# Loading a weight tensor in runs of two rows instead of one

### What is the reference?

```python
# x (512, 512, 64)  W1 (64, 128, 512)  W2 (64, 512, 128), all float32
h = einsum('bdc,cid->bci', x, W1) + b1
h = (h - m1) * (g1 * rsqrt(v1 + EPS)) + be1
h = relu(h)
y = einsum('bci,cdi->bcd', h, W2) + b2
y = (y - m2) * (g2 * rsqrt(v2 + EPS)) + be2
out = sigmoid(transpose(y, (0, 2, 1)))
```

### Which lines change?

A lot of W2 was one DMA: partition `d` got row `d` of each of eight channels, in runs of one row of 128 floats (512 bytes). It is now two DMAs. Partition `2 d + two` holds rows `2 d` and `2 d + 1` of channel `2 pair + two`, for four pairs, in runs of two rows (1 KB); one DMA fills the even partitions, the other the odd ones. The transposes are unchanged, so their results stand in another order; ScalarE's copy puts channels together again, with a channel's even rows ahead of its odd ones, and VectorE's eviction reads the products in that order. The scales of W2 get the same order by one more VectorE copy (256 elements), made once.

```diff
-        scale1, shift1, scale2 = prm1[1], prm1[0], prm2[1]
+        scale1, shift1, scale2 = prm1[1], prm1[0], prm2[3]
...
-        lot_uses = {lot: homes[:n + 1].count(homes[n]) for n, lot in enumerate(all_lots)}
+        lot_dmas = [2 if phase == 1 else 1 for _, phase, _, _ in all_lots]
+        lot_uses = {lot: sum(dmas for home, dmas in zip(homes[:n + 1], lot_dmas) if home == homes[n])
+                    for n, lot in enumerate(all_lots)}
...
-                src = (W1[c, :, bass.ts(j, P)].rearrange("c i d -> i c d") if phase == 0 else
-                       W2[c, bass.ts(j, P), :].rearrange("c d i -> d c i"))
-                sp.dma_start(raw[home][:, :, :], src).then_inc(raw_loaded[home], 16)
+                if phase == 0:
+                    sp.dma_start(raw[home][:, :, :], W1[c, :, bass.ts(j, P)].rearrange("c i d -> i c d")
+                                 ).then_inc(raw_loaded[home], 16)
+                else:
+
+                    rows = W2[c, bass.ts(j, P), :].rearrange("(pair two) (d r) i -> two d pair (r i)", two=2, r=2)
+                    for two in range(2):
+                        sp.dma_start(raw[home][two::2, :, :].rearrange("p (pair r) i -> p pair (r i)", r=2),
+                                     rows[two]).then_inc(raw_loaded[home], 16)
...
-                nc.scalar.activation(wt[:, g * BANK:(g + 1) * BANK], banks[g % len(banks)][:, :],
-                                     ACT.Copy).then_inc(prep_copied, 1)
+                made = banks[g % len(banks)][:, :]
+                place = wt[:, g * BANK:(g + 1) * BANK]
+                if phase == 1:
+
+                    made = made.rearrange("p (c r d two) -> p c two r d", c=GC // 2, r=2, two=2)
+                    place = place.rearrange("p (c two r d) -> p c two r d", c=GC // 2, r=2, two=2)
+                nc.scalar.activation(place, made, ACT.Copy).then_inc(prep_copied, 1)
...
-                    nc.vector.tensor_tensor(out_tile(half, k, t)[:, :, g * GC:(g + 1) * GC],
-                                            mm_bank[g % MM_BANKS][:, :].rearrange("p (c d) -> p d c", c=GC),
-                                            shifts[:, :, g * GC:(g + 1) * GC], ALU.add).then_inc(group_taken, 1)
+                    place = out_tile(half, k, t)[:, :, g * GC:(g + 1) * GC].rearrange("p (d r) c -> p d r c", r=2)
+                    shift = shifts[:, :, g * GC:(g + 1) * GC].rearrange("p (d r) c -> p d r c", r=2)
+                    nc.vector.tensor_tensor(place, mm_bank[g % MM_BANKS][:, :].rearrange(
+                        "p (c r d) -> p d r c", c=GC, r=2), shift, ALU.add).then_inc(group_taken, 1)
...
+                    step(nc.vector.tensor_copy(scale2.rearrange("p (r d two) -> p two d r", r=2, two=2),
+                                               g_.rearrange("p (two d r) -> p two d r", two=2, r=2)))
```

More of the change, by code:

```diff
@@ L380, in scale2 @@
                     pool.wait_ge(bn2_ready, 1)
-                scale_lot(half, 1, k, q, s2t[:, k, :, :].rearrange("p c two -> p (c two)")
+                scale_lot(half, 1, k, q, s2t[:, k, :, :].rearrange("p c r -> p (c r)")
                           [:, q * LOT * GC:(q + 1) * LOT * GC])
@@ L853, in _ @@
                     dve.wait_ge(bn_turned, 2)
-                    nc.vector.tensor_copy(s2t[:, :, :, :].rearrange("p k c two -> p two k c"),
+                    nc.vector.tensor_copy(s2t[:, :, :, :].rearrange("p k c r -> p r k c"),
                                           scale2_bank[:, 0:CHUNKS * C].rearrange(
-                                              "p (two k c) -> p two k c", k=CHUNKS, two=2)
+                                              "p (r k c) -> p r k c", k=CHUNKS, r=2)
                                           ).then_inc(bn2_ready, 1)
```

### What does the profiler show before the change?

How to read it: one execution, slowest core, us unless ns; L and a number is a source line. 1 busy time by engine, 2 the same in 40 slices (tenths; PEclk the granted TensorE clock), 3 DMA queues, 4 the chain that set the end, 5 groups by cost and what they waited for, 6 DMA issues and landing times.

```text
span 704.7 us, 14737 instructions
## 1 busy us (share of the span) xinstructions
PE 664.2 (94%) x5892; PEld 656.6 (93%) x5892; DVE 489.6 (69%) x827; ACT 412.3 (58%) x612; POOL 411.5 (58%) x322
## 2 busy tenths in 40 slices
PE   2989999999999999999999999899999999999992
PEld 1989999999998999999998999899999999999992
DVE  2659877486565797888866555455568898698872
ACT  1546546546677776667664544344477666666662
POOL 1768788787799518162506787788888715271100
PEclk9999999999999999999999999999999999999997
DMA  9999998999949689999999889878694579998487
GB/s 322 295 276 347 336 353 300 377 348 310 337 171 334 206 312 350 331 360 351 345 411 370 313 324 418 323 289 334 229 376 154 181 240 362 358 355 318 204 334 294
DMA packets 125860, 221.07 MB, mean 314 GB/s; under 512 B 4768, under 2 KB 104800, under 8 KB 105312
## 3 DMA queue, kind: packets, MB, share of 16 engines
q1 hardware_dynamic: 114032, 136.13, 58.2%
q10 hardware_dynamic: 11760, 83.99, 29.8%
HBM read 136.09 MB, written 84.02 MB: 312 GB/s over the span
## 4 chain that ended last, share of the span: by engine, by line
PE 70%; DMA 13%; DVE 6%; POOL 4%; issue 3%; SPq 2%; ACT 1%; POOLq 0%; ACTq 0%; DVEq 0%
PE bank L464 26%; PE bank L478 23%; PE bank L426 13%; DMA raw<-L_rec_W 8%; PE bank L442 8%; DMA slot<-r_x 4%; DVE raw L733 2%; POOL raw L362 2%; DVE spread L758 2%; POOL packed L374 1%; DVE slot L775 1%; SPq L244 1%; DVE h L724 1%; DMA turned<-L_rec_W 1%; SPq L277 0%
## 5 line engine op out<-in xcount | busy, mean ns | idle before, releaser
L464 PE MATMUL bank<-turned,wt 128*128 128x128 f32 x2048 | 272.1, 276 | 2.6 <-ACT turned L559 1.9
L464 PEld LDWEIGHTS bank<-turned,wt 128*128 128x128 f32 x2048 | 249.3, 192 | 4.9 <-ACT turned L559 3.8
L478 PE MATMUL bank<-wt,h 128*128 128x128 f32 x2048 | 246.6, 275 | 1.2 <-DVE slot L775 1.2
L374 POOL COPY packed<-slot 128x512 f32<-128x512 f32 x168 | 196.2, 1173 | 87.5 <-PE bank L426 44.1
L478 PEld LDWEIGHTS bank<-wt,h 128*128 128x128 f32 x2048 | 237.2, 192 | 1.8 <-issue 1.2
L559 ACT ACTIVATE turned<-bank 128x512 f32<-128x512 f32 x256 | 152.1, 595 | 113.2 <-PE bank L426 113.1
L724 DVE TENSOR_TENSOR h<-bank,h 128x512 f32<-128x512 f32 x192 | 132.3, 690 | 107.9 <-PE bank L464 107.8
L775 DVE TENSOR_TENSOR slot<-bank,spread 128x512 f32<-128x512 f32 x224 | 152.7, 689 | 33.4 <-PE bank L478 24.9
L569 ACT ACTIVATE wt<-bank 128x512 f32<-128x512 f32 x192 | 113.5, 595 | 106.2 <-PE bank L442 98.8
L597 ACT ACTIVATE slot<-slot 128x1024 f32<-128x1024 f32 x112 | 115.1, 1052 | 44.5 <-DVE slot L775 44.2
L362 POOL TENSOR_TENSOR raw<-raw,s2t 128x1024 f32<-128x1024 f32 x40 | 75.5, 1901 | 85.4 <-DMA raw<-L_rec_W 85.4
(11 more groups left out here) (56 smaller groups left out, 184.5 us busy)
## 6 DMA issues: line engine op xcount, KB each, us to landing
slot<-r_x SPq DMA_DIRECT2D x64, 1024.0 KB, 10.3
out<-slot ACTq DMA_DIRECT2D x56, 1024.0 KB, 8.0
raw<-L_rec_W SPq DMA_DIRECT2D x68, 512.0 KB, 9.8
kept_w<-wt ACTq DMA_DIRECT2D x16, 1024.0 KB, 6.9
wt<-kept_w SPq DMA_DIRECT2D x16, 1024.0 KB, 4.9
out<-spread ACTq DMA_DIRECT2D x8, 1024.0 KB, 7.9
spread<-L_rec_W SPq DMA_DIRECT2D x12, 512.0 KB, 11.5
turned<-L_rec_W SPq DMA_DIRECT2D x8, 512.0 KB, 9.9
```

The lines of the kernel that those rows point to most:

```text
L374: nc.gpsimd.tensor_copy(packed_of(half, j, t, g)[:, :, :], x_tile(half, t)[:, :, g * GC:(g + 1) * GC].rearrange("p d c -> p c d")).then_in ...
L464: mm = nc.tensor.matmul(mm_bank[g % MM_BANKS][:, c * P:(c + 1) * P], wt_c[:, g * GC + c, :], turned[g % 2][:, c, :], start=True, stop=True)
L478: mm = nc.tensor.matmul(mm_bank[g % MM_BANKS][:, c * P:(c + 1) * P], h[:, g * GC + c, t * P:(t + 1) * P], wt_c[:, g * GC + c, :], start=Tr ...
```

### What were the times without the change?

| | |
|---|---|
| median of 3 runs | 710.04 us (707.41 to 713.25) |
| the profiled execution, its own time | 706.53 us |
| its span | 704.7 us |
| TensorE matmul busy | 664.2 us (94%) |
| VectorE busy | 489.6 us (69%) |
| ScalarE busy | 412.3 us (58%) |
| GpSimd busy | 411.5 us (58%) |
| mean granted clock of TensorE | 0.993 |
| DMA packets, bytes | 125860, 221.07 MB |
| phase 1, first half | about 230 to 360 us |
| phase 1, second half | about 550 to 690 us |

### What did the forecast say?

TensorE was taken to set the pace in and just before the expand stages; of 7.5 us lost there (5.6 us plus some 2 us), 4 to 5 us counted as won, giving 705.5 us, range 699 to 712.

### What happened to the run time?

The edit saved 0.6% of the run time.

The kernel after takes 704.0 us (median of 7 runs, 702.51 to 708.95), the one before 709.25 us in 7 runs beside them: ratio 0.994, 95% interval 0.9912 to 0.9967. It is faster by 0.6%, about 4 us.

A forecast was written before the change was run, and what follows sets the result against it.

The forecast's parts named there:

- TensorE sets the pace in the expand stages, and its few waits are all that can be won: Expand stages and just before: TensorE, 109 ns a record, falls behind in few stretches, mainly three thin ones 5.6 us short.
- The price of 1 KB packets, guessed halfway between those of 512 bytes and of the large packets: Load queue: 512-byte packets about 16 bytes a nanosecond per engine, large ones 25; halfway saves about 24 us of DMA time.
- the forecast's estimate of 113 us for W2: Load queue before the change: the 56 lots of W2 (29 MB) cost about 113 us of all 16 engines.
- Where the waits lie: Three thin stretches, in the expand stages and just before, at 160, 168 and 170 records against 183: 5.6 us short together.
- its 7.5 us: Expand stages and just before: TensorE's shortfall, 5.6 us in three thin stretches plus some 2 us in neighbouring ones.
- The neighbouring stretches, put at some 2 us: Stretches beside the three thin ones: some 2 us more that faster W2 loads can give back.
- Counting 4 to 5 us because part of each wait is for a buffer: TensorE's stretches behind: of 7.5 us, 4 to 5 us won, since part of each wait is for a buffer, not transfer.
- The rival, an eviction by VectorE 10% longer: Expand chunks: VectorE, 33.9 us, would set the pace; 1.1 us more in six chunks, about 717 us; slower by over 1%: 0.12.
- The split into two DMAs, taken as 56 cheap issues: SyncE's queue: 56 more issues, listed among the added work; no time given for them.

### Why was the prediction right?

The time (705.5 us forecast, 704.0 us measured) and the reason held; a term, a place and a link of the mechanism were off.

**TensorE sets the pace in the expand stages, and its few waits are all that can be won: right, and this is the main cause.** Runs of two rows let W2 land in time. The expand stages, cut from their first batch of products, fell from 246.99 to 242.04 us. Before, TensorE stood still in them for 3.7 us, in four waits that go back to late lots of W2, and its records took 1.2 us longer; after, they followed without a gap. With the load split in two DMAs but kept in runs of one row the kernel took 708.74 us against 708.28 us before, and those stages 247.30 us; with two DMAs in runs of half a row 731.46 us and 266.25 us. With half of W2 not loaded at all it took 703.75 us and the same 242.04 us. So the run length is what counts, and the change already has all that W2's transfers can give there. That holds with the DMAs on every second partition: with the same 1 KB runs on the lower and the upper 64 partitions the kernel took 720.96 us.

**The price of 1 KB packets, guessed halfway between those of 512 bytes and of the large packets: too cheap.** The forecast took 24 us off the time that the load queue keeps the 16 DMA engines busy; it was 15.5 us. From the forecast's estimate of 113 us for W2 (29.36 MB) that is a fall to about 98 us, 19 bytes a nanosecond on each engine. The run with half of W2 left out prices 1 KB packets directly: 45.2 us for 14.68 MB, 20 bytes a nanosecond. By the Trainium skill, "DMA: Bandwidth & Descriptors", section Specifications, transfers from 512 bytes on run at line rate. The traces here disagree: 1 KB packets go faster than 512-byte ones, and the stores' packets, 7.1 KB on average, go at 25 bytes a nanosecond. The mistake in size cost nothing, since the waits were short: 15.5 us was enough to end them all in the expand stages.

**Where the waits lie: half wrong.** The forecast put 2.5 of its 7.5 us (23 records) into the stretch just before the first expand stage, where W2's first chunk is prepared. Nothing was to be won there: GpSimd's own packing of x and scaling of W2 set the pace. With half of W2 not loaded GpSimd was busy without a stop from 200 to 230 us, no load stood in the chain, and the stretch took as long as before. From GpSimd's first late packed group (a copy of x) to the first batch of products the profiled execution took 39.50 us before and 43.07 us after; it was 42.92 us with two DMAs of one-row runs, 43.15 us with half-row runs, and 39.47 us with one DMA of half a lot. So there the second DMA, not the run length, went with a loss of some 3.5 us; why its lots came later there was not found. These are single profiled executions. The medians don't confirm a loss of that size (without the second DMA the kernel took 703.75 us against 704.0 us), and a gain of 4.95 us less 3.57 us would leave 1.4 us where the interval of the ratio allows 2.3 to 6.2. How much of that loss an ordinary run pays stays open. The neighbouring stretches, put at some 2 us, lacked 25 records, 2.7 us.

**Counting 4 to 5 us because part of each wait is for a buffer: the size was right, the reason wasn't.** The expand stages gave back all of their 4.95 us, and the stretch ahead of them nothing, so that the size came out was in part luck. Of TensorE's 3.7 us of waits there, 2.5 us were directly for GpSimd's scaling of a late lot. The other 1.2 us the forecast missed: a late lot was paid for beyond its own wait. GpSimd, in order, turned the shift rows later, and VectorE, which took 1.24 us for a shuffle and an eviction against TensorE's 1.33 us for the same group, caught up only slowly. In the kernel before its shuffles stayed last in the chain from 609 to 628 us; after, neither they nor W2 appear in it.

**The rival, an eviction by VectorE 10% longer: didn't happen, and its price was too high.** The eviction took 690 ns against 689 ns, and ScalarE's reordering copy 596 ns against 595 ns. The forecast added up VectorE's records to 33.9 us a chunk, against 35.0 us of TensorE's; but the records overlap, and in an undisturbed chunk of the kernel before VectorE was busy 31.0 us of 35.57 us. So 2.2 us more would, by estimate, still have fitted.

**The split into two DMAs, taken as 56 cheap issues: it is what the layout costs.** Alone it moved the time by +0.2% (-0.1 to +0.5%), so the length of the runs gained about 0.8% and the split may have taken a little back.

### What carries over to other kernels?

Where TensorE is full and the DMA engines nearly so, look at a load's packet length before its bytes: doubling 512-byte runs took 15.5 us off the queue and 4.95 us off the stages that waited for it, and it pays only until those waits are gone. A load that is late by little can cost more than its own wait, when an in-order engine has the next job behind it and the engine after that has little slack. When a layout forces a load into two DMAs, try which partitions each one writes.

### What did the runs show of the hardware that was not expected?

- **Which partitions a DMA writes.** Two 256 KB DMAs of 1 KB runs onto the even and the odd partitions landed in 6.7 us (median) and the kernel took 704.0 us; onto the lower and the upper 64 partitions they landed in 9.2 us, it took 720.96 us, and the load queue was busy 34 us longer. By the Trainium skill, "SBUF — State Buffer", section "Door 1: The DMA port swizzle", partitions 0 to 63 reach only 8 of 16 ports and 64 to 127 the other 8, while its formula gives every second partition all 16. The two measurements agree with that; no run here varied the ports alone.
- **TensorE's clock after a wait.** From 220 to 230 us the granted clock was 0.83 in all four profiled executions with two DMAs a lot, so part of that time was at 1.2 GHz. TensorE had just waited 2.5 to 4.3 us for a packed group (GpSimd's copy of x). It was 1.00 in the two executions with one DMA a lot, where no wait there was above 0.6 us.
